# The exponential of a router's softmax moves from ScalarE to GpSimd

**Trace summary.** The page is one execution under the profiler, slowest core; times in us unless marked ns, Lnnn a source line. Parts: engine busy times, 40 slices in busy tenths (PEclk is TensorE's granted clock), DMA queues, the critical chain, the costliest instruction groups (busy, mean ns, idle before and its releaser), DMA issues.

```text
span 94.5 us, 1509 instructions; the slowest of 8 cores (92.5 to 94.5 us)
## 1 busy us (share of the span) xinstructions
PE 72.3 (77%) x377; PEld 59.9 (63%) x377; DVE 73.2 (77%) x124; ACT 44.2 (47%) x78; POOL 43.9 (46%) x36
## 2 busy tenths in 40 slices
PE   1939999699253699999299999999669739965800
PEld 1938953499142599997199888676458438846600
DVE  0089189998979756396729998999999999999480
ACT  3204407659240377799860784918706703800000
POOL 3025033571849400722719419579699915060400
PEclk9999999999995555899999999999999999999997
DMA  0989999960000000000001799400000000000003
GB/s 0 205 252 314 314 345 331 300 257 7 0 0 0 0 3 0 0 0 0 0 14 45 153 160 369 166 7 0 0 0 0 0 0 0 0 0 0 0 0 111
DMA packets 3335, 7.93 MB, mean 84 GB/s; under 512 B 376, under 2 KB 888, under 8 KB 3328
## 3 DMA queue, kind: packets, MB, share of 16 engines
q1 hardware_dynamic: 3184, 7.58, 26.8%
q10 hardware_dynamic: 144, 0.26, 1.1%
HBM read 7.57 MB, written 0.28 MB: 83 GB/s over the span
## 4 chain that ended last, share of the span: by engine, by line
DVE 31%; issue 27%; PE 17%; DMA 14%; ACT 3%; DVEq 2%; POOLq 1%; POOL 1%; SPq 0%; ACTq 0%
DVE sphi L749 10%; DMA wraw<-gates 8%; DMA first_sb<-first 4%; DVE msk L761 4%; PE ps L393 3%; PE ps L329 3%; DVE wgt L792 2%; PE ps L389 2%; PE ps L288 2%; DVE xh L701 2%; PE ps L292 2%; PE ps L390 2%; DVE vg L653 2%; DMA gates<-gT 2%; DVE h2lo L715 2%
## 5 line engine op out<-in xcount | busy, mean ns | idle before, releaser
L252 POOL TENSOR_TENSOR wlo<-wraw,whi 128x512 fp32r<-128x512 f32 x16 | 24.7, 1560 | 16.2 <-ACT whi L476 8.5
L522 ACT ACTIVATE gel<-ps,late_sb 128x512 f32<-128x512 f32 (+1 forms) x40 | 23.0, 602 | 18.6 <-PE ps L393 18.4
L753 DVE TENSOR_TENSOR splo<-gel,sphi 128x1024 fp32r<-128x1024 f32 x14 | 23.4, 1673 | 1.5
L425 PE MATMUL ps<-sphi,wlo 128*128 128x256 f32 (+1 forms) x44 | 15.2, 345 | 5.8 <-DVE splo L753 5.7
L749 DVE CAST sphi<-gel 128x1024 fp32r<-128x1024 f32 x16 | 15.9, 991 | 4.1 <-PE ps L427 2.3
L389 PE MATMUL ps<-h2hi,wlo 128*128 128x512 f32 (+1 forms) x40 | 15.3, 386 | 0.8 <-ACT h2hi L513 0.8
L393 PE MATMUL ps<-h2lo,whi 128*128 128x512 f32 (+1 forms) x40 | 15.0, 390 | 0.7 <-DVE h2lo L715 0.7
L390 PE MATMUL ps<-h2hi,whi 128*128 128x512 f32 (+1 forms) x40 | 15.1, 380 | 0.0
L259 POOL TENSOR_TENSOR acc<-acc,msk 128x512 f32<-128x512 f32 x6 | 10.4, 1737 | 9.9 <-DVE msk L761 9.7
L426 PE MATMUL ps<-splo,whi 128*128 128x256 f32 (+1 forms) x44 | 14.6, 333 | 0.0
L427 PE MATMUL ps<-sphi,whi 128*128 128x256 f32 (+1 forms) x44 | 14.6, 333 | 0.0
(11 more groups left out here) (95 smaller groups left out, 88.6 us busy)
## 6 DMA issues: line engine op xcount, KB each, us to landing
wraw<-w SPq DMA_DIRECT2D x8, 512.0 KB, 11.2
wraw<-gates SPq DMA_DIRECT2D x8, 256.0 KB, 8.1
late_sb<-late SPq DMA_DIRECT2D x1, 540.0 KB, 6.9
x_sb<-x ACTq DMA_DIRECT2D x1, 256.0 KB, 4.3
k_sb<-k SPq DMA_DIRECT2D x1, 256.0 KB, 5.9
out<-outT SPq DMA_DIRECT2D x2, 128.0 KB, 1.7
wm_first_sb<-wm_first SPq DMA_DIRECT2D x1, 128.0 KB, 4.2
first_sb<-first SPq DMA_DIRECT2D x1, 64.5 KB, 4.0
```

What stands on the lines that cost most here:

```text
L252: pool.tensor_tensor(wlo[:, e, c], wraw[:, e, c], whi[:, e, c].bitcast(F32), ALU.subtract).then_inc(s["w_split"], 1)
L425: pe.matmul(to[:, c], lo, sphi[:, e % 2, j, c], start=(j == 0), stop=False)
L522: act.activation(gel[:, e % 2, j, c], ps_u[j][:, c], ACT.Gelu, bias=b1c[:, n:n + 1]).then_inc(s["gel_ready"], 1)
L753: dve.tensor_tensor(split_part(splo, e, part), split_part(gel, e, part), split_part(sphi, e, part).bitcast(F32), ALU.subtract).then_inc(s[ ...
```

**Timings so far.**

- time, median of 3 runs: 96.39 us (95.75 to 96.41)
- the profiled execution: its time, and the span of its slowest core: 96.15 us, 94.5 us
- spans of all cores: 92.5 to 94.5 us
- busy in the span: PE, DVE, ACT, POOL: 72.3, 73.2, 44.2, 43.9 us
- table loads on ACT: 4, mean 1283 ns

**Reference program.**

```python
h = _layernorm(x) * (1 + ca) + sa
x = x + ga * attention(h, k, v, scale)
h = _layernorm(x) * (1 + cb) + sb                       # 512 tokens of 128 features on each core

logits = h @ Wr + br                                    # 8 experts
topv, _ = lax.top_k(logits, 2)
masked = jnp.where(logits >= topv[:, 1:2], logits, -jnp.inf)
weights = jax.nn.softmax(masked, axis=-1)               # the gates
hid = gelu(einsum('td,edh->eth', h, W1) + b1, approximate=False)
expert_out = einsum('eth,ehd->etd', hid, W2) + b2       # every expert on every token
x = x + gb * einsum('etd,te->td', expert_out, weights)
```

**Patch.**

`ex = exp(dlt)` on ScalarE, with the table loads before and after it, becomes `ex = euler ** dlt` on GpSimd, where `euler` is a tile of 128x32 filled with e at the start. On GpSimd it stands between the two rests of expert 1.

```diff
+        euler = sb("euler", [P, TT, E])
...
                 pool.wait_ge(s["zeroed"], 2)
+                pool.memset(euler[:, :, :], math.e).then_inc(s["euler_ready"], 1)
                 pool.affine_select(out=ident[:, :], in_=ident[:, :], compare_op=ALU.not_equal, fill=1.0,
...
                 for part in range(2):
+                    if part == 1:
+                        pool.wait_ge(s["euler_ready"], 1)
+                        pool.wait_ge(s["dlt_ready"], 1)
+                        pool.tensor_tensor(ex[:, :, :], euler[:, :, :], dlt[:, :, :], ALU.pow).then_inc(s["ex_ready"], 1)
                     pool.wait_ge(s["sp_hi"], rounded_count(POOL_RESTS, part))
                     pool.tensor_tensor(split_part(splo, POOL_RESTS, part), split_part(gel, POOL_RESTS, part),
...
                 for e, h in EARLY_ORDER[1:]:
                     for j in range(HC):
                         gelu(e, j, h)
-                table(ACT.Exp, 0)
-                act.wait_ge(s["dlt_ready"], 1)
-                act.activation(ex[:, :, :], dlt[:, :, :], ACT.Exp).then_inc(s["ex_ready"], 1)
-                table(ACT.Gelu, 1)
                 for j in range(HC):
                     gelu(2, j)
```

More of the change, by code:

```diff
@@ L1 @@
+import math
 from contextlib import ExitStack
@@ L158, in adaln_block @@
         gates_out = sem("gates_out")
-        names = """zeroed ident_ready cexp c1 crec sil_ready mod_ps mod_ready mod2_ps mod2_copied mod2_step mod2_ready
+        names = """zeroed ident_ready euler_ready cexp c1 crec sil_ready mod_ps mod_ready mod2_ps mod2_copied mod2_step mod2_ready
             ga_ps ga_copied ga_step ga_ready k_stat k_aggr k_var k_rstd xkh_ready kfac_ps kfac_ready ks_ready ks_ps kT_ready
```

**Effect.** Slower: a run takes 4.7% more time than it did.

The changed kernel takes 100.82 us (100.1 to 102.01, 4 runs) where the kernel before takes 96.08 us (95.75 to 96.41, 4 runs): a ratio of 1.047, with a 95% interval of 1.041 to 1.053. It is slower. The profiled execution took 101.18 us, its slowest core 99.6 us.

A forecast was written before the change was run, and what follows sets the result against it. The router's chain through the gates' turn on TensorE was taken to bound the kernel; a 5.4 us power makes `ex` 3.1 us later, passed on whole: 96.4 + 3.1 = 99.5 us, range 95.8 to 101.2.

The forecast's parts named there:

- What bounds the kernel there: Around the change, the router's chain (table load, exponential, gates, their turn on TensorE) delays expert 0's second half and expert 2's rounding.
- What is removed: The exponential and its table load (1.28 us) leave the chain; the load back to gelu is worth nothing by itself.
- The price of the power: On GpSimd, 32 columns estimated at about 5.8 us, 5.4 us taken; `ex` ready at 46.25 us, 3.1 us later.
- The clock: TensorE's pause before the gates grows from 1.7 to nearly 5 us, perhaps costing granted clock; the range's upper side.
- Nothing is won back, and the delay passes on whole: GpSimd's rest of expert 1 again holds the gates' write (2.08 us), so the whole 3.1 us reaches the end.

**Why the prediction was right, and where its sum fell short.**

The main cause: the power of e on GpSimd takes 5.85 us for its 128x32 elements, and the router's gates wait for it. Before the change the masked product that reads the exponential started 2.44 us behind the end of `dlt` (median of eight cores), after it 6.17 us. With the power over 8 of the 32 columns it took 1.99 us and the kernel 96.57 us against 100.82. With the whole power still on GpSimd but the exponential back on ScalarE the kernel took 96.22 us. With no power and 3.74 us of copies ahead of ScalarE's exponential it took 101.24 us. So it is the delay on the chain and not GpSimd's occupation.

- *What bounds the kernel there* was said to be the router's chain through the turn of the gates on TensorE to the rounding of expert 2. Right: that rounding started 5.1 us later when the gates came late, whichever engine made them late. It holds for a delay only: with the exponential back on ScalarE and the power beside it, the gates' write no longer met GpSimd's rest and the rounding started 1.9 us earlier than before the change, but the end came only 0.15 us earlier.
- *What is removed*: of the two table loads only the first was said to lie on the chain, and some 0.5 us to be the gain if the exponential never held VectorE up. Right: with no exponential anywhere the end came only 0.43 us earlier than before the change, and the time was 0.996 times that before (0.990 to 1.002).
- *The price of the power*: an estimate of 5.8 us was worked out from 544 ns for one column and 714 for two, and 5.4 us went into the sum, in case more columns shared one pass. Measured 5.85 us; the estimate was the better number. That it came so near is in part luck: the same line gives 1.75 us for 8 columns, and 1.99 were measured. With 5.85 us, and with most cores having had their exponential a little sooner than the core whose rows were read, the later start is 3.7 us instead of the 3.1 us forecast. This is the first term that was mis-sized.
- *The clock*: that the longer pause of TensorE may cost some of it was named and left to the upper side of the range. The fall came on all eight cores: TensorE waited 5.1 to 6.0 us instead of 1.7 to 1.9 (nearly 5 were forecast), its granted clock went from 1.00 to 0.50 (the 1.2 GHz level), and the turn of the gates took 1.01 us instead of 0.61. With 20 products of the identity run in the pause the clock stayed at 1.00 and expert 2 started 1.5 us earlier. This is the second term, and it should have stood in the sum with what is left of it at the end.
- *Nothing is won back, and the delay passes on whole*: the first half held where it was argued, at the write of the gates, which GpSimd's rest held up again (2.05 us, before the change 2.08). The second half failed. From the start of expert 2 to the last output the kernel took 42.4 us instead of 43.1, so 0.7 us came back; on the mean of the eight cores VectorE's 12 rests there took 1.25 us less and its 12 roundings 0.57 us more. What decides the length of this stretch stays open: with the copies ahead of the exponential it took 42.7 us, with the 20 products 43.4, though expert 2 started 5.1 and 3.6 us later than before the change. Held against the 42.4 us of the changed kernel, the 43.4 us take 1.0 of the clock's 1.5 us back, so that only 0.57 us show at the end.

Together: 3.73 us later at the masked product, 1.40 us more up to expert 2, 0.68 us given back make 4.45 us, against a measured change of 4.74 us between the medians and of 4.5 us by the ratio of 1.047; 3.1 us were forecast. The direction and the range held (99.5 us, 95.8 to 101.2, against 100.82), with a fall of the clock that was not in the sum and a give-back that was ruled out partly cancelling. The 0.57 us for the clock rest on one profiled execution of each kernel and are not resolved by the times.

**What to carry to other kernels.**

Before a function moves to a slower engine, price it there by the number of its columns, from the smallest calls of the same operation already in the trace: here 0.54 and 0.71 us for one and two columns gave 5.8 us for 32, and 5.85 us came, though the same line was 0.24 us low at 8 columns. Free time on the receiving engine does not help an operation on which the longest chain waits. What leaves the old engine is worth only what the chain gains by it: here a table load of 1.28 us and the exponential behind it, taken away altogether, brought the end 0.43 us forward. And a pause on TensorE that grows (here from 1.7 to some 5.5 us) was paid twice up to the next stage, once as waiting and once at the lower clock behind it; of the second part (1.5 us) only 0.57 us reached the end, behind a stage in which VectorE set the pace.

**What the runs showed of the hardware.**

A power on GpSimd cost 0.55 us for 4x1, 0.72 for 128x2, 1.99 for 128x8 and 5.85 for 128x32: 0.16 us for each further column from 8 to 32. GpSimd's subtraction of 128x512 took 1.25 us at its quickest, so the power is some 65 times dearer per column.

The power did not slow VectorE, other work of GpSimd did. While the power ran, VectorE's rest of 128x1024 took 1.23 us and the gates' write 0.19 us; beside GpSimd's subtractions the same two took 2.13 and 2.05 us, and the rest once 3.19. The Trainium skill, page "SBUF — State Buffer", section "SBUF: two separate sides", says that a VectorE operation with two inputs in SBUF and a GpSimd operation that reads SBUF share one port pair, and that whichever starts first holds it for its whole instruction. The subtractions here agree: on core 2 of the kernel after, the gates' write began 0.34 us into GpSimd's rest and ended with it (at 49.64 and 49.59 us). The power, which also reads two tiles in SBUF, does not, and the measurement decides.

TensorE's granted clock showed a third value, 0.81, between its two levels. In the kernel after it held on all eight cores from 57 to 60 us on, with products of 512 columns 0.26 us apart instead of 0.23. In the experiments it came by pairs of cores (2 and 3, 6 and 7 with the power over 8 columns), on a whole die (cores 4 to 7 with the copies ahead of the exponential) or on none (with the 20 products in the pause). It cost nothing that can be seen, as in these rows of the kernel with the power over 8 columns (span and mean granted clock by core):

```profile
core 1: 94.2 us, clock 0.938
core 2: 94.7 us, clock 0.801
core 3: 93.5 us, clock 0.805
...
core 5: 94.8 us, clock 0.915
core 6: 93.5 us, clock 0.795
```

Nor does it explain the slowdown: with the 20 products no core of the profiled execution was at 0.81 behind the gates, and that kernel took 100.63 us against 100.82. VectorE sets the pace of that stage, busy for 3.65 to 3.90 of each 4 us between 60 and 88 us on the slowest core of the kernel after. The Trainium skill, page "TensorE: Matmul & The Clock Gate", section "Seeing it yourself", names a peak-current limiter that takes a whole die to 13/16 of 2.4 GHz; 13/16 is 0.81, so the value agrees, but here cores 2 and 3 stood at 0.81 from 40 to 84 us while core 1 of the same die stood at 1.00.
